# Last edge loop of a graph network: pairs of 128-edge units, each with its own node block

### What is the reference?

```python
def _L3_gnn_ref(x, edge_index, edge_attr, W_edge, b_edge, W1, b1, W2, b2, eps, gamma, beta):
    src, dst = (edge_index[0], edge_index[1])
    e = edge_attr @ W_edge + b_edge
    msg = jax.nn.relu(x[src] + e)
    agg = jax.ops.segment_sum(msg, dst, num_segments=x.shape[0])
    h = (1.0 + eps) * x + agg
    ...
```

### Which lines change?

The layer 3 loop goes by pairs of units of 128 edges. Each unit has its own start, its own node block, its own half of a PSUM bank (no accumulation over the two) and its own addition to `AGG`. There are 208 pairs in place of 220 steps, rings of 8 in place of 10, and 16 steps to a loop body in place of 20. SyncE issues the two loads of the first unit of a pair, ScalarE those of the second, six pairs ahead. The mask is made from the edge's node, the numbers 0 to 127 and the unit's first node in one operation, and the small subtraction `h_dl` ahead of it is gone. The setup lays out the list of units and stores it to DRAM, and layer 3 reads it back to all partitions.

```diff
+PAIRS3 = 16
+RING3 = 8
+TURNS3 = PAIRS3 // RING3
+STEPS3 = -(-((E + W * (P - 1)) // P) // (2 * PAIRS3)) * PAIRS3
+ITERS3 = STEPS3 // PAIRS3
+UNITS = 2 * STEPS3
+UNIT_COLS = -(-UNITS // P)
+LOAD_LEAD3 = 6
...
+            @block.scalar
+            def _(act):
+                act.wait_ge(units_ready, 1)
+                act.dma_start(io["units"], unit_list[:].rearrange("o c u -> o (c u)")).then_inc(self.units_stored, 16)
+                act.wait_ge(self.units_stored, 16)
...
+                t.link(dve, nc.vector.tensor_scalar(units_i[:], edges[:], float(P - 1), None, ALU.add))
+                t.link(dve, nc.vector.tensor_scalar(units_i[:], units_i[:], 7, None, ALU.arith_shift_right))
+                nc.vector.memset(first_unit[:, 0:1], 0.0)
+                t.link(dve, nc.vector.tensor_copy(units[:], units_i[:]))
+                t.link(dve, nc.vector.tensor_tensor_scan(first_unit[:, 1:W + 1], zero_w[:], units[:], 0.0,
+                                                         ALU.add, ALU.add))
+                t.link(dve, nc.vector.scalar_tensor_tensor(unit_shift[:], first_unit[:, 0:W], -float(P), start[:, 0:W],
+                                                           ALU.mult, ALU.add))
+                t.link(dve, nc.vector.tensor_tensor(unit_jump[:, 1:W], unit_shift[:, 1:W], unit_shift[:, 0:W - 1],
+                                                    ALU.subtract))
+                after = lambda t: t[:, 1:W].unsqueeze(1).to_broadcast([P, UNIT_COLS, W - 1])
+                t.link(dve, nc.vector.tensor_tensor(unit_passed[:], unit_no[:].unsqueeze(2)
+                                                    .to_broadcast([P, UNIT_COLS, W - 1]), after(first_unit), ALU.is_ge))
+                nc.vector.tensor_tensor(unit_jumped[:], unit_passed[:], after(unit_jump), ALU.mult)
+                t.link(dve, nc.vector.tensor_reduce(units_at[:, 0, :], unit_passed[:], AX.X, ALU.add))
+                t.link(dve, nc.vector.tensor_reduce(units_at[:, 1, :], unit_jumped[:], AX.X, ALU.add))
+                nc.vector.scalar_tensor_tensor(units_at[:, 1, :], unit_no[:], float(P), units_at[:, 1, :], ALU.mult,
+                                               ALU.add).then_inc(units_laid, 1)
                 dve.wait_ge(spread_out, 1)
                 nc.vector.tensor_copy(self.win[:], self.ps[:, 1, 0:STEPS])
                 nc.vector.tensor_copy(self.off[:], self.ps[:, 1, 2 * P:2 * P + STEPS])
                 nc.vector.tensor_scalar(self.win_col[:], self.ps[:, 1, 0:STEPS], float(P), None, ALU.mult)
+                dve.wait_ge(units_out, 1)
+                for x in range(2):
+                    last = nc.vector.tensor_copy(unit_list[:, x, :], self.ps[0:1, 2 + x, 0:UNITS])
+                last.then_inc(units_ready, 1)
...
+                pe.wait_ge(units_laid, 1)
+                for x in range(2):
+                    for j in range(UNIT_COLS):
+                        last = nc.tensor.transpose(self.ps[:, 2 + x, j * P:(j + 1) * P],
+                                                   units_at[:, x, j:j + 1].to_broadcast([P, P]), self.ident[:])
+                last.then_inc(units_out, 1)
...
-        ld = [self.sem(f"h_edges_in{k}") for k in range(RING)]
-        xg = [self.sem(f"h_rows_in{k}") for k in range(RING)]
-        once, zeroed = self.sem("h_once"), self.sem("h_zeroed")
+        ld = [self.sem(f"h_edges_in{k}") for k in range(RING3)]
+        xg = [self.sem(f"h_rows_in{k}") for k in range(RING3)]
+        once, zeroed, listed, columns = (self.sem("h_" + x) for x in ("once", "zeroed", "listed", "columns"))
         edge_ready, pre_ready, msg_ready, hot = (self.sem("h_" + x) for x in ("edge", "pre", "msg", "hot"))
-        summed, added, locals_ready, tick = (self.sem("h_" + x) for x in ("summed", "added", "locals", "tick"))
+        summed, added, tick = (self.sem("h_" + x) for x in ("summed", "added", "tick"))
         with ExitStack() as ctx:
             sb = lambda name, shape, dt=F32: self.sb(ctx, name, shape, dt)
             We = sb("We", [P, D])
-            sd = sb("h_sd", [P, RING, 2, 2], I32)
-            attr = sb("h_attr", [P, RING, SE])
-            rows = sb("h_rows", [P, RING, 2, D])
+            unit = sb("h_unit", [P, 2, UNITS], I32)
+            unit_col = sb("h_unit_col", [P, UNITS])
+            sd = sb("h_sd", [P, RING3, 2, 2], I32)
+            attr = sb("h_attr", [P, RING3, 2, P])
+            rows = sb("h_rows", [P, RING3, 2, D])
             pre = sb("h_pre", [P, 2, 2, D])
             msg = sb("h_msg", [P, 2, 2, D])
-            dl = sb("h_dl", [P, 2, 2])
             oh = sb("h_oh", [P, 4, P])
             block = ctx.enter_context(nc.Block())
 
             def step(i, b):
 
-                return i * UNROLL + b, b % RING, i * TURNS + b // RING
+                return i * PAIRS3 + b, b % RING3, i * TURNS3 + b // RING3
 
             def loop(eng, body):
                 body(0)
-                with eng.Fori(1, ITERS - 1) as i:
+                with eng.Fori(1, ITERS3 - 1) as i:
                     body(i)
-                body(ITERS - 1)
+                body(ITERS3 - 1)
+
+            def load_unit(eng, s, k, q):
+
+                wait_pos(eng, summed, s - RING3 + 1)
+                o = eng.value_load(unit[0:1, 1, bass.ds(2 * s + q, 1)], min_val=0, max_val=EP - P)
+                eng.dma_start(sd[:, k, q, :], io["sd"][bass.ds(o, P), :]).then_inc(ld[k], 16)
+                eng.dma_start(attr[:, k, q, :], io["attr128"][:, bass.ds(o, P)]).then_inc(ld[k], 16)
 
             @block.sync
             def _(sp):
+                sp.dma_start(unit[:].rearrange("p c u -> p (c u)"),
+                             io["units"].to_broadcast([P, 2 * UNITS])).then_inc(listed, 16)
                 sp.dma_start(We[:], io["W_edge"]).then_inc(once, 16)
+                sp.wait_ge(listed, 16)
 
                 def body(i):
-                    for b in range(UNROLL):
+                    for b in range(PAIRS3):
                         s, k, _ = step(i, b)
-                        wait_pos(sp, summed, s - RING + 1)
-                        o = sp.value_load(self.off[0:1, bass.ds(s, 1)], min_val=0, max_val=EP - SE)
-                        sp.dma_start(sd[:, k, :, :], io["sd"][bass.ds(o, SE), :]
-                                     .rearrange("(p t) c -> p t c", t=2)).then_inc(ld[k], 16)
-                        sp.dma_start(attr[:, k, :], io["attr128"][:, bass.ds(o, SE)]).then_inc(ld[k], 16)
+                        load_unit(sp, s, k, 0)
 
                 body(0)
                 V1, V2, eps = last["V1"], last["V2"], last["eps"]
@@ -1880,9 +1943,9 @@
                 sp.dma_start(V2[:], io["V2"].rearrange("(t p) n -> p t n", p=P)).then_inc(self.last_in, 16)
                 for name in ("c1", "c2", "gamma", "beta"):
                     sp.dma_start(last[name][:], io[name]).then_inc(self.last_in, 16)
-                with sp.Fori(1, ITERS - 1) as i:
+                with sp.Fori(1, ITERS3 - 1) as i:
                     body(i)
-                body(ITERS - 1)
+                body(ITERS3 - 1)
 
             @block.gpsimd
             def _(pool):
@@ -1890,9 +1953,9 @@
                 pool.sem_inc(tick, 1)
 
                 def body(i):
-                    for b in range(UNROLL):
+                    for b in range(PAIRS3):
                         _, k, it = step(i, b)
-                        pool.wait_ge(ld[k], 32 * (it + 1))
+                        pool.wait_ge(ld[k], 64 * (it + 1))
                         pool.sem_inc(tick, 1)
                         for q in range(2):
                             pool.indirect_dma_start(
@@ -1906,81 +1969,88 @@
 
                 def edge(i, b):
                     s, k, it = step(i, b)
-                    pe.wait_ge(ld[k], 32 * (it + 1))
+                    pe.wait_ge(ld[k], 64 * (it + 1))
                     wait_pos(pe, pre_ready, s - 1)
-                    by_tile = attr[:, k, :].rearrange("f (p t) -> f t p", t=2)
                     for q in range(2):
-                        ins = nc.tensor.matmul(ps[:, b % 2, q * D:(q + 1) * D], by_tile[:, q, :], We[:], start=True,
-                                                stop=True)
+                        ins = nc.tensor.matmul(ps[:, b % 2, q * D:(q + 1) * D], attr[:, k, q, :], We[:], start=True,
+                                               stop=True)
                     ins.then_inc(edge_ready, 1)
 
                 def body(i):
-                    for b in range(UNROLL):
-                        s = i * UNROLL + b
-                        if not (isinstance(s, int) and s + 1 == STEPS):
+                    for b in range(PAIRS3):
+                        s = i * PAIRS3 + b
+                        if not (isinstance(s, int) and s + 1 == STEPS3):
                             edge(i, b + 1)
                         pe.wait_ge(msg_ready, s + 1)
                         pe.wait_ge(hot, s + 1)
-                        wait_pos(pe, added, s - 1)
+                        wait_pos(pe, added, 2 * (s - 1))
```

(85 more changed lines are left out.)

### What does the profiler show before the change?

One profiled execution on the slowest core, in us unless ns is written; L12 is line 12 of the kernel. 1 busy time (PEld: TensorE's weight loads), 2 busy tenths in 40 slices (PEclk: granted clock), 3 DMA queues, 4 the chain that ended last, 5 costly groups with the idle time before them and its releaser, 6 DMA issues. The chain is left out here.

```text
span 3837.6 us, 69248 instructions
## 1 busy us (share of the span) xinstructions
PE 3263.9 (85%) x19244; PEld 2299.0 (60%) x19244; DVE 2792.1 (73%) x6063; ACT 1758.2 (46%) x3275; POOL 2367.2 (62%) x1782
## 2 busy tenths in 40 slices
PE   4889998987477877799998999979999797777776
PEld 2555555556254554567776677756777555555553
DVE  5677777755676766788888889878898565666664
ACT  2677777774454654533344333343433222222225
POOL 4577777776888884155554555555555525777770
PEclk9899999998798898999999999989999899999998
DMA  9633333344798998699997999979999815566651
GB/s 359 212 71 81 75 73 79 76 85 95 162 232 181 215 229 200 150 213 228 230 230 160 213 232 234 230 144 213 224 235 227 175 41 142 159 158 157 159 150 37
DMA packets 1202533, 649.40 MB, mean 169 GB/s; under 512 B 964034, under 2 KB 1163116, under 8 KB 1201324
## 3 DMA queue, kind: packets, MB, share of 16 engines
q1 hardware_dynamic: 1038828, 516.64, 55.2%
q0 software_dynamic: 163520, 130.66, 19.9%
HBM read 371.18 MB, written 112.07 MB: 126 GB/s over the span
## 5 line engine op out<-in xcount | busy, mean ns | idle before, releaser
L1337 POOL DMA_INDIRECT sums<-l_total,l_place x450 | 743.6, 1653 | 626.2 <-issue 382.6
L1177 PE MATMUL ps<-Thi 128*128 128x400 f16 x1600 | 551.0, 344 | 195.4 <-DVE l_L L1379 181.6
L1201 PE MATMUL ps<-Hhi,l_PThi 128*128 128x256 f16 x2500 | 685.1, 274 | 11.7 <-DMA l_PTlo<-l_elo 11.7
L1201 PE MATMUL ps<-Hlo,l_PThi 128*128 128x256 f16 x2500 | 684.8, 274 | 0.0
L1201 PE MATMUL ps<-Hhi,l_PTlo 128*128 128x256 f16 x2500 | 684.8, 274 | 0.0
L548 PE MATMUL ps<-prod,oh 128*128 128x512 f32 x880 | 512.5, 666 | 67.8 <-ACT prod L493 37.8
L303 POOL DMA_INDIRECT counts<-times,cell x280 | 502.5, 1795 | 94.4 <-issue 90.1
L420 POOL DMA_INDIRECT rows<-in_x_blocks,rec x440 | 423.3, 962 | 209.9 <-issue 122.8
L1177 PE MATMUL ps<-Tlo,Thi 128*128 128x400 f16 x1600 | 550.1, 344 | 0.0
L1177 PE MATMUL ps<-Thi,Tlo 128*128 128x400 f16 x1600 | 549.3, 343 | 0.0
L1379 DVE SCALAR_TENSOR_TENSOR l_L<-ps,betas,l_L 128x400 f32<-128x400 f32 x800 | 479.1, 628 | 93.2 <-PE ps L1177 52.5
(11 more groups left out here) (246 smaller groups left out, 5635.1 us busy)
## 6 DMA issues: line engine op xcount, KB each, us to landing
l_L<-counts SPq DMA_DIRECT2D x100, 1600.0 KB
counts<-zeros SPq DMA_DIRECT2D x25, 1600.0 KB, 12.0
counts<-l_L SPq DMA_DIRECT2D x25, 1600.0 KB, 6.9
l_ids<-in_ids SPq DMA_DIRECT2D x75, 384.0 KB
h_attr<-in_attr SPq DMA_DIRECT2D x220, 128.0 KB
l_attr<-in_attr SPq DMA_DIRECT2D x75, 192.0 KB
sums<-l_total,l_place POOLq DMA_INDIRECT x450
rows<-in_x_blocks,rec POOLq DMA_INDIRECT x440
```

Of the source, the lines that this page charges most:

```text
L1177: last = nc.tensor.matmul(ps[:, c % 4, 0:SC], T[a][:, t, q], T[b][:, t, cols], start=(t, a, b) == (0, 0, 0), stop=(t, a) == (1, 1))
L1201: last = nc.tensor.matmul(ps[:, 6 + k, 0:D], PT[a][:, k, t, :], HS[b][:, t, :], start=(t, a, b) == (0, 0, 0), stop=(t, a) == (W - 1, 1))
L1337: pool.indirect_dma_start(out=self.io["sums"], out_offset=bass.IndirectOffsetOnAxis(ap=place[:, k, q:q + 1], axis=0), in_=total[:, k, q, : ...
```

### What were the times without the change?

| | us |
|---|---|
| measured, median of 3 | 3831.76 (3830.0 to 3841.8) |
| profiled execution | 3839.33 |
| its span | 3837.6 |
| PE busy | 3263.9 (85%) |
| VectorE (DVE) busy | 2792.1 (73%) |
| GpSimd (POOL) busy | 2367.2 (62%) |
| ScalarE (ACT) busy | 1758.2 (46%) |
| first to last gather of layer 3 | 3192.4 to 3741.5 |

### What did the forecast say?

VectorE was taken as the new limit at 2.7 us a step: 208 x 2.7 = 562 us, 12 us more; with 8 for setup and 3 for the read-back, 3832 + 23 = 3855 us, range 3805 to 3895.

### Faster or slower?

New time over old: 1.0336, so slower.

The kernel takes 3962.89 us (3955.2 to 3969.55) beside 3834.45 us for the kernel before on the same chip: the ratio is 1.0336, with a 95% interval of 1.0319 to 1.0352. The forecast was slower, at 3855 us; the time lies far outside the range of 3805 to 3895 us.

The account below looks back on a forecast made before the run.

Parts of the forecast that it names:

- GpSimd sets the pace at 2.50 us, and 12 steps fewer are worth 30 us.: Layer 3 loop: GpSimd's row gathers limit each step to about 2.50 us; 208 pairs for 220 steps save 30 us.
- VectorE becomes the new limit.: Layer 3 loop: with more work per step, VectorE replaces GpSimd as the limit, at 2.7 us for 2.50.
- VectorE's step: 2.9 us at worst, 2.5 at best; I take 2.7.: Layer 3 step on VectorE: 1.81 us less h_dl, plus second addition, longer masks and two register reads; 2.7 us taken.
- the worst case: VectorE's layer 3 step at 1.81 - 0.15 + 0.42 + 0.1 + 0.7 = 2.9 us, reads about 0.9 in place of 0.23.
- The setup costs 8 us.: Setup: second chain of VectorE operations, eight transposes and an awaited table store add 8 us, about half operations, half store.
- 3 us to read the list back: Before the loop's first load in layer 3: reading the table back adds an estimated 3 us.
- The way to the other side: Layer 3 loop: reads overlap, VectorE stays under 2.5 us, 30 us won, 11 lost, 3813 us; faster by over 0.3% had 0.37.

### Why was the prediction wrong in its size?

**Main cause.** The change made the kernel 3.4% slower (3962.9 us for 3834.5) because of the place of two register reads in VectorE's program. Each reads a unit's block number from SBUF and costs VectorE's sequencer 0.56 us in its instructions; both stand between the masks and the addition `h_pre`, and the masks cover only a part of them. VectorE stands there for 0.9 us in a step, its step grows to 3.02 us, and it takes the pace from GpSimd, whose gathers allow 2.50. With the same two reads moved behind `h_pre` the kernel took 3839.4 us, 0.9996 of the time before (3842.6 us in that series). A second cause is the length of VectorE's loop code: at each of ten turns it stands 3.3 us for instructions, with two packets of code moving between its branch and its next instruction. With 8 pairs to a body in place of 16 the kernel took 3936.0 us (1.0246 for 1.0336). With both edits it took 3823.2 us, 0.9946.

**"GpSimd sets the pace at 2.50 us, and 12 steps fewer are worth 30 us."** Right where VectorE leaves it the pace. With both causes away the loop got 28.9 us shorter (554.6 to 525.7), at 2.50 us a pair.

**"VectorE becomes the new limit."** Right, with GpSimd's gathers 3.19 us a pair for 2.50, and it gave the direction. The rows that VectorE waited 149 us for before hold it for 7 us after.

**"VectorE's step: 2.9 us at worst, 2.5 at best; I take 2.7."** This is the step that failed first: the uncovered cost of the two reads was put too low. The sum with its terms at their worst was the one to take; 2.7 had no row behind it and was the middle between a computed and a hoped-for value. The step measures 3.02 us. VectorE stands 0.91 us before `h_pre`, where the worst case had 0.23 + 0.7 = 0.93. That this agrees is in part luck. A read was put near 0.5 us and two at 0.9 uncovered, although the masks were to cover some of them. Measured, two reads take 1.3 us with the gaps between their instructions (0.556 us of instructions each: 303 ns the load, 190 the register operations, 23 the assertion, 40 the address), some 0.2 us pass from them to `h_pre`, and the masks cover 0.61 us of the whole. What was missing from 2.9 to 3.02 are small terms: from the start of the first addition to the masks it is 0.89 us where the sum had 0.33 + 0.42 = 0.75, as the second addition starts 0.56 us after the first, and the masks take 0.61 us where it had 0.50; from `h_pre` to the addition it is 0.61 for 0.70. At 3.02 us the 208 pairs take 628 us where the forecast had 562, which is 66 us of the miss.

**What the forecast did not have at all: the code at the turns.** Ten stands of 3.3 us are 33 us. No row of the kernel before shows such a stand; what could have raised the question is that the loop body was to grow on VectorE (from 286 to 326 instructions in the traces). The loop was forecast 12 us longer and came out 118.4 us longer; beside the 66 and the 33 us, some 6 are the way from the last gather to the last addition, 11.2 us for 5.5.

**"The setup costs 8 us."** Its stage ends 8.7 us later, but the first gather behind it is only 4.1 us later, as the loads there are issued after the stores of zeros, which before were still moving. The term was right for the stage and twice too large for the kernel. **"3 us to read the list back"**: right; from the stage's first DMA to the first gather of layer 3 it is 7.9 us (3185.8 to 3193.7) for 4.6 before (3187.8 to 3192.4). The traces cannot add these two up: that gather is only 1.3 us later than before, and with the same layers ahead of it, it lies between 3193.7 and 3206.3 us in the five kernels with the change, so the stages between differ by more than these terms from trace to trace.

**The way to the other side**, that the reads overlap with the masks and with each other (3813 us): the trace shows the reads one behind the other, at their full length, with the masks covering 0.61 us of them. But behind `h_pre`, an operation of 0.69 us, one read does hide wholly, and with the code stall away too the kernel came to 3823 us. Covering the reads was possible, and the program order decided against it.

**ScalarE's loads**, moved there because each unit has its own start, cost nothing that shows. With them taken away (a load of 256 edges by SyncE for both units, which leaves out the second unit's own start) the kernel took 3976.6 us, a ratio of 1.0346 for 1.0336, not less than with them; and with them in place, the reads moved and 8 pairs to a body, the pace was GpSimd's 2.50 us.

### What carries over to other kernels?

A register read costs VectorE's sequencer half a microsecond here, and is free only as far as the operations handed over before it still run: put reads directly behind the longest operation of a step, not ahead of the one that others wait for. When a step gets more instructions, look at the loop's turns as well: a stand for "issue" once in a round, with packets on the instruction queue, was code being fetched here, and a shorter body removed it. In a sum with an uncovered cost, compute which operation covers how much of it; do not take the middle of best and worst.

### What did the runs show of the hardware?

- A read of one value from SBUF to a register takes VectorE's sequencer 303 ns for the load alone, SyncE's 272, ScalarE's 282, and with what goes with it 556 ns on VectorE. The Trainium skill names, in DMA: Bandwidth & Descriptors, section Latency and other measured facts, about 600 ns as the least for a `tensor_load`; the whole read is near that, the load alone half of it, and here the measurement decides.
- The register reads ran ahead of a busy engine: with one read between `h_pre` (0.69 us) and the next addition in the program, the addition started 0.60 us after `h_pre`, as without it (0.61), and in that kernel's trace the read's load had begun at 3480.1, before `h_pre` at 3480.39. In the kernel before, the same read showed as 0.2 us of "issue" wherever `h_pre` had waited for its rows.
- A loop body of 326 VectorE instructions (counted in the trace) stood 3.3 us at each turn, with two instruction packets of 8 KB between the branch and the next instruction, and 55 in 579 us; bodies of 286 and 164 took 0.3 us for the same jump. In the kernel without ScalarE's loads (324 instructions) the stand was 4.4 us, as the first packet started 1.1 to 1.4 us behind the branch. That was not expected and is not explained.
- The stands of VectorE at the turns leave PE without work for up to 5 us (its longest waits there are 5.4 us for the additions and 5.0 us for `h_msg`), and behind each of the ten the granted clock falls from its upper level, 2.4 GHz, to the lower, 1.2: it was 1.00 from 3353.5 to 3396 us, 0.50 from 3401.3 to 3408.0, behind the stand at 3396.6, and 1.00 again from 3408.2 to 3449. The mean from 3300 to 3600 us was 0.95, and 1.00 in the kernel before; with 8 pairs to a body it was 1.00 from 3241 to 3820 us.
